# Attention maxima and exponentials of a fused Mamba and attention kernel: two heads per instruction, both quads' maxima ahead of both quads' exponentials, and Mamba's dense layers queued bank by bank

**Trace summary.** The page is one execution under the profiler, slowest core; times in us unless marked ns, Lnnn a source line. Parts: engine busy times, 40 slices in busy tenths (PEclk is TensorE's granted clock), DMA queues, the critical chain, the costliest instruction groups (busy, mean ns, idle before and its releaser), DMA issues. The chain is left out here.

```text
span 17934.0 us, 221069 instructions
## 1 busy us (share of the span) xinstructions
PE 13034.1 (73%) x62344; PEld 6101.8 (34%) x62344; DVE 11134.1 (62%) x15442; ACT 7872.2 (44%) x14938; POOL 3103.2 (17%) x2596
## 2 busy tenths in 40 slices
PE   5577777777777777777777777777777777777767
PEld 2333333333333333333333333333333333333332
DVE  6756666566665666655666656666556665566733
ACT  2344344443445434444344443444544445443434
POOL 2302122011220212211122110221202122021200
PEclk8788888888888888888888888888888888888888
DMA  1111111112111121111111111121111111111110
GB/s 40 51 32 33 50 38 49 25 32 51 37 46 30 31 48 37 48 36 34 36 37 50 38 33 34 36 54 36 35 36 34 51 38 47 26 32 49 38 38 15
DMA packets 378736, 691.91 MB, mean 39 GB/s; under 512 B 51888, under 2 KB 250544, under 8 KB 373760
## 3 DMA queue, kind: packets, MB, share of 16 engines
q1 hardware_dynamic: 377440, 676.42, 15.7%
HBM read 567.09 MB, written 106.46 MB: 38 GB/s over the span
## 5 line engine op out<-in xcount | busy, mean ns | idle before, releaser
L1219 DVE TENSOR_REDUCE max<-PS 128x1 f32<-128x384 f32 (+3 forms) x7776 | 4357.9, 606 | 4024.8 <-PE PS L781 3291.9
L997 ACT ACTIVATE big<-PS 128x384 f32<-128x384 f32 (+2 forms) x9216 | 3853.0, 479 | 4712.1 <-PE PS L806 3645.8
L781 PE MATMUL PS<-k_stack,big 128*128 128x384 bf16 (+2 forms) x9216 | 2725.7, 367 | 1522.4 <-DVE max L1219 831.1
L806 PE MATMUL PS<-big,k_stack 128*128 128x384 bf16 (+2 forms) x9216 | 2559.6, 351 | 793.3 <-ACT big L997 351.9
L1288 POOL TENSOR_TENSOR ring<-ring 128x768 f32<-128x768 f32 x1536 | 2800.7, 1823 | 1896.5 <-DVE ring L1140 1752.4
L890 ACT ACTIVATE ring<-delta,a_neg 128x384 f32<-128x384 f32 x3072 | 1718.8, 611 | 2652.7 <-DVE ring L1140 2627.1
L621 PE MATMUL PS<-ring,W 128*128 128x384 f32 x6144 | 2739.5, 574 | 46.1 <-DVE ring L1129 46.0
L1140 DVE TENSOR_TENSOR_SCAN ring<-ring,last 128x384 f32<-128x384 f32 x2048 | 2331.4, 1179 | 238.5 <-ACT ring L890 118.2
L825 PE MATMUL PS<-big,v_aug 128*32 128x384 f32 (+2 forms) x18432 | 2117.2, 532 | 385.2 <-ACT big L997 384.3
L1283 POOL COPY last<-ring 128x2 f32<-128x2 f32 x1024 | 210.1, 205 | 11559.8 <-DVE ring L1140 11559.8
L781 PEld LDWEIGHTS PS<-k_stack,big 128*128 128x128 bf16 x9216 | 884.3, 103 | 2992.0 <-DVE max L1219 1745.9
(11 more groups left out here) (174 smaller groups left out, 10771.6 us busy)
## 6 DMA issues: line engine op xcount, KB each, us to landing
ring<-c_dram SPq DMA_DIRECT2D x1536, 192.0 KB, 3.0
parts_dram<-parts SPq DMA_DIRECT2D x288, 288.0 KB, 2.1
k_stack<-parts_dram SPq DMA_DIRECT2D x576, 144.0 KB, 5.1
big<-parts_dram SPq DMA_DIRECT2D x576, 144.0 KB
big<-params SPq DMA_DIRECT2D x16, 3084.0 KB, 12.7
h_dram<-ring SPq DMA_DIRECT2D x16, 576.0 KB, 2.8
hA<-h_dram SPq DMA_DIRECT2D x16, 576.0 KB, 3.7
big<-zero_dram SPq DMA_DIRECT2D x32, 288.0 KB
```

What stands on the lines that cost most here:

```text
L781: x = mm(dst, q_stack[:, r, h + j, qb * P:(qb + 1) * P], k_stack[:, r, h + j, c * C3:c * C3 + cols], start=True, stop=not diag)
L806: x = mm(PS[:, base, s:C3], k_stack[:, r, h, kb * P:(kb + 1) * P], q_stack[:, r, h, qc * C3 + s:(qc + 1) * C3], start=True, stop=not diag)
L997: A(wts[:, n % 8, s:C3], PS[:, bank(step), s:C3], ACT.Exp, scale=HD ** -0.5).then_inc(S[READ[step]], 1)
L1219: reduce(max3[:, qb, h:h + n, c], PS[:, b0:b0 + n, 0:cols], AX.X, ALU.max).then_inc(S[READ[("max", q, i)]], 1)
```

**Starting point.**

| | before |
|---|---|
| time, median of 3 runs | 17928.46 us |
| profiled execution, its own time | 17935.83 us |
| span of that profile | 17934.0 us |
| TensorE matmul busy | 13034.1 us (73%) |
| VectorE busy | 11134.1 us (62%) |
| ScalarE busy | 7872.2 us (44%) |
| GpSimd busy | 3103.2 us (17%) |
| mean granted TensorE clock | 0.85 of full speed |

**Task.**

```python
h = concat([x @ W + pe, txt], axis=1)                 # 16 x 1152 x 128
# Mamba, two layers: 256 inner channels, 16 states each
xs = silu(conv4(h @ Wi_x) + cb); dt, B, C = split(xs @ Wx)
delta = softplus(dt @ Wdt + bdt)
state_t = exp(delta_t * A) * state_(t-1) + (delta_t * xs_t) * B_t
y_t = sum_n state_t * C_t + xs_t * Dsk
h = layernorm((y * silu(z)) @ Wo + h)
# the block: 8 heads of 16, chosen experts for two of the attentions
att(q, k, v) = softmax(q @ k.T * 16 ** -0.5) @ v       # 1152 x 1152 per head
temporal_out = xt + causal att(xt);  spatial_out = att(xn)
h = h + att(q from spatial_out, k and v from temporal_out) @ out_w.T
h = h + gelu(layernorm(h) @ w1.T) @ w2.T
```

**Change tried.** Scores are now handled two heads at a time everywhere: TensorE fills two banks, one VectorE instruction takes 768 columns to two maxima, and one ScalarE instruction takes the exponentials of two heads. The ring is two double banks in place of four single ones, also for steps that need one bank. For each attention the maxima of both quads come first, with nothing or with dense steps of Mamba and attention among them, and then the exponentials of both quads, with scan steps of Mamba among them. The seams between the parts of the attention and the pieces of Mamba move accordingly: no scan is woven into the maxima, and the H part of Mamba now ends before scan 24 of layer 0 where it ended before scan 18. Mamba's dense layers are emitted as three single-bank steps ("chunk"), so that attention steps can stand between the banks in TensorE's queue. The arithmetic is the same.

```diff
-PAIRED = (0, 4)
...
+CHUNKED = ("cen", "conv", "z", "dbc", "dt")
...
-    return order + [("affine", L), ("sum",)]
+    steps = []
+    for s in order + [("affine", L), ("sum",)]:
+        steps += [("chunk", s, c) for c in range(CH)] if s[0] in CHUNKED else [s]
+    return steps
...
-    return [(qc, kb, h) for qc in range(CH) for kb in range(3 * qc + 3 if a == TEMPORAL else NB) for h in range(4)]
...
-def heads_at_once(q):
-
-    return 2 if q in PAIRED else 1
...
-def max_units(q):
-    a, n = TURN[q // 2], heads_at_once(q)
-    return [(h, qb, c) for h in range(0, 4, n) for qb in range(NB) for c in range(qb // 3 + 1 if a == TEMPORAL else CH)]
+    return [(qc, kb, p) for qc in range(CH) for kb in range(3 * qc + 3 if a == TEMPORAL else NB) for p in range(2)]
...
+def max_units(a):
+    return [(p, qb, c) for p in range(2) for qb in range(NB) for c in range(qb // 3 + 1 if a == TEMPORAL else CH)]
...
-    def among(chain, q):
-
-        left = [k for k in range(len(max_units(q)))]
-        pairs = (len(left) - sum("max" in g for g in chain)) // 2
-        groups, given = [], 0
-        for c, g in enumerate(chain):
-            if "max" in g:
-                k = left.pop(0)
-                g = [(s, q, k) if s in ("max", "top") else s for s in g]
-            groups.append(g)
-            while given < pairs * (c + 1) // len(chain):
-                k = [left.pop(0), left.pop(0)]
-                groups.append([(w, q, i) for w in ("max", "top") for i in k])
-                given += 1
-        while left:
-            k = [left.pop(0) for _ in range(min(2, len(left)))]
-            groups.append([(w, q, i) for w in ("max", "top") for i in k])
-        return groups + [[("split", q)], [("turn", q, 0), ("rows", q, 0)], [("turn", q, 1), ("rows", q, 1)], [("rows_in", q)]]
+    def tops(q):
+
+        n = len(max_units(TURN[q // 2]))
+        return [[(w, q, i) for w in ("max", "top") for i in range(k, min(k + 2, n))] for k in range(0, n, 2)]
+
+    def rows(q):
+
+        return [[("split", q)], [("turn", q, 0), ("rows", q, 0)], [("turn", q, 1), ("rows", q, 1)], [("rows_in", q)]]
+
+    def mixed(groups, others):
+
+        steps, given = [], 0
+        for k, g in enumerate(groups):
+            steps += g
+            goal = len(others) * (k + 1) // len(groups)
+            steps += alone(others[given:goal])
+            given = goal
+        return steps
 
     def weights(q, groups):
 
         units = score_units(TURN[q // 2])
         steps, given = [], 0
         n = len(units) // 2
-        for m in range(n + 2):
+        for m in range(n + 1):
             if m < n:
                 steps += [("exp", q, 2 * m), ("exp", q, 2 * m + 1)]
             goal = len(groups) * (m + 1) // n
             for g in groups[given:goal]:
                 steps += [s for s in g if s not in ("max", "top")]
             given = max(given, goal)
-            if m % 2 == 0 and m > 0:
-                steps.append(("weigh", q, 2 * m - 4))
-                if m == n or units[2 * m][0] != units[2 * m - 4][0]:
-                    steps.append(("read", q, units[2 * m - 4][0]))
+            if m > 0:
+                steps.append(("weigh", q, 2 * m - 2))
+                if m == n or units[2 * m][0] != units[2 * m - 2][0]:
+                    steps.append(("read", q, units[2 * m - 2][0]))
         return steps
...
-    second = alone(among([], 0)) + weights(0, among(parts(SPATIAL, 1) + parts(SPATIAL, 0), 1))
-    second += [("stack", 2, 1), ("stack", 2, 0)]
-    second += weights(1, among(post(0), 2))
-    second += [("stack", 3, 1), ("stack", 3, 0)] + alone(values(SPATIAL))
-    second += weights(2, among(post(1) + out(TEMPORAL) + parts(CROSS, 1), 3))
-    third = [("stack", 4, 1)] + weights(3, post(2))
-    third += [("stack", 5, 1)] + alone(post(3) + out(SPATIAL) + parts(CROSS, 0)) + [("stack", 4, 0), ("stack", 5, 0)] + alone(values(CROSS))
-    fourth = alone(among([], 4)) + weights(4, among([], 5))
-    fifth = weights(5, post(4)) + [("mlp_weights",)] + alone(post(5) + out(CROSS)) + norm(5) + [("affine5",)]
+    t_tops = mixed(tops(0), []) + rows(0)[0] + mixed(tops(1), rows(0)[1:]) + rows(1)[0]
+    t_exps = weights(0, rows(1)[1:] + parts(SPATIAL, 1) + parts(SPATIAL, 0)) + [("stack", 2, 1), ("stack", 2, 0)]
+    t_exps += weights(1, post(0)) + [("stack", 3, 1), ("stack", 3, 0)]
+    s_tops = mixed(tops(2), post(1) + values(SPATIAL) + out(TEMPORAL)) + rows(2)[0] + mixed(tops(3), rows(2)[1:]) + rows(3)[0]
+    s_exps = weights(2, rows(3)[1:] + parts(CROSS, 1)) + [("stack", 4, 1)] + weights(3, post(2)) + [("stack", 5, 1)]
+    turn = alone(post(3) + out(SPATIAL) + parts(CROSS, 0)) + [("stack", 4, 0), ("stack", 5, 0)] + alone(values(CROSS))
+    c_tops = mixed(tops(4), []) + rows(4)[0] + mixed(tops(5), rows(4)[1:]) + rows(5)[0]
+    c_exps = weights(4, rows(5)[1:]) + weights(5, post(4)) + [("mlp_weights",)]
+    end = alone(post(5) + out(CROSS)) + norm(5) + [("affine5",)]
     for m in range(4):
         for x in range(2):
-            fifth += [("fc1", m, x), ("gelu", m, x)]
+            end += [("fc1", m, x), ("gelu", m, x)]
     for x in range(2):
-        fifth += [("fc2", x), ("result", x)]
-    return first, second, third, fourth, fifth + [("store",)]
...
-RING_BANKS = 4
...
-    if step[0] in ("exp", "lvar", "r1", "r2", "denom") or (step[0] == "max" and heads_at_once(step[1]) == 1):
-        return 1
-    return 2
...
+        USE[_s] = len(USE)
+FULL = {s: f"full{x % 2}" for s, x in USE.items()}
+READ = {s: f"read{x % 2}" for s, x in USE.items()}
...
-SPLIT = M_ORDER.index(("scan", 0, 18))
-DENSE = M_ORDER.index(("sums", 0))
-SECOND = M_ORDER.index(("scan", 1, 0))
-REST = M_ORDER.index(("scan", 1, 30))
-ENTRY = M_ORDER.index(("scan", 0, 0))
+def place(*step):
+    return M_ORDER.index(step)
+
+
+ENTRY = place("scan", 0, 0)
+SPLIT = place("scan", 0, 24)
 
 
 def beside(next_too):
 
-    a = [of("A", p) for p in A_PARTS]
-    order = woven(a[0], of("R", M_ORDER[SPLIT:DENSE]))
-    order += woven(a[1], of("R", M_ORDER[DENSE:SECOND]))
-    order += woven(a[2], of("R", M_ORDER[SECOND:REST]))
-    order += woven(a[3], of("R", M_ORDER[REST:]) + (of("H", M_ORDER[:ENTRY]) if next_too else []))
-    return order + (woven(a[4], of("H", M_ORDER[ENTRY:SPLIT])) if next_too else a[4])
+
+    first, t_tops, t_exps, s_tops, s_exps, turn, c_tops, c_exps, end = [of("A", p) for p in A_PARTS]
+    rest, head = of("R", M_ORDER), of("H", M_ORDER) if next_too else []
+    second = place("scan", 1, 0)
+    order = woven(first, rest[SPLIT:place("scan", 0, 40)]) + t_tops
+    order += woven(t_exps, rest[place("scan", 0, 40):place("sums", 0)])
+    order += woven(s_tops, rest[place("sums", 0):second])
+    order += woven(s_exps, rest[second:place("scan", 1, 27)])
+    order += woven(turn, rest[place("scan", 1, 27):place("sums", 1)])
+    order += woven(c_tops, rest[place("sums", 1):] + head[:ENTRY])
+    if not next_too:
+        return order + c_exps + end
+    order += woven(c_exps, head[ENTRY:place("scan", 0, 14)])
+    return order + woven(end, head[place("scan", 0, 14):SPLIT])
...
-        wts = big[:, 4 * T:4 * T + 8 * C3].rearrange("p (r t) -> p r t", r=8)
+        wts = big[:, 4 * T:4 * T + 8 * C3].rearrange("p (r i t) -> p r i t", r=4, i=2)
...
-            return RING0 + USE[step][0]
+            return RING0 + 2 * (USE[step] % 2)
...
-                def dense(pairs, rows=P):
-                    for c in range(CH):
-                        for i, (lhsT, rhs) in enumerate(pairs):
-                            x = mm(PS[0:rows, c, 0:C3], lhsT, rhs[:, c * C3:(c + 1) * C3], start=(i == 0), stop=(i == len(pairs) - 1))
+                def dense(pairs, c, rows=P):
+                    for i, (lhsT, rhs) in enumerate(pairs):
+                        x = mm(PS[0:rows, c, 0:C3], lhsT, rhs[:, c * C3:(c + 1) * C3], start=(i == 0), stop=(i == len(pairs) - 1))
...
-                        dense(terms).then_inc(S["m_full"], 1)
+                        x = dense(terms, c)
+                        if c == CH - 1:
+                            x.then_inc(S["m_full"], 1)
...
-                        h, qb, c = max_units(q)[i]
+                        p, qb, c = max_units(a)[i]
...
-                        for j in range(heads_at_once(q)):
+                        for j in range(2):
                             dst = PS[:, base + j, 0:cols]
-                            x = mm(dst, q_stack[:, r, h + j, qb * P:(qb + 1) * P], k_stack[:, r, h + j, c * C3:c * C3 + cols],
+                            x = mm(dst, q_stack[:, r, 2 * p + j, qb * P:(qb + 1) * P], k_stack[:, r, 2 * p + j, c * C3:c * C3 + cols],
                                    start=True, stop=not diag)
...
-                        x = mm(PS[:, base, s:C3], k_stack[:, r, h, kb * P:(kb + 1) * P],
-                               q_stack[:, r, h, qc * C3 + s:(qc + 1) * C3], start=True, stop=not diag)
-                        if diag:
```

(101 more changed lines are left out.)

67 lines of the change are left out of this document (19 added, 48 removed).

**Estimate beforehand.** No engine was taken to bound the whole span; TensorE's single queue holds both hand-overs, maxima with VectorE and exponentials with ScalarE. The terms summed to about 1,040 us per element against roughly 1,080: 17,400 us, range 16,750 to 18,150.

**Effect.** Run time went down by 4.5%.

| | before | after |
|---|---|---|
| time, median of 3 runs | 17928.46 us | 17132.62 us (17107.02 to 17135.19) |
| ratio | 1 | 0.9548, 95% interval 0.9527 to 0.957 |
| span of the profile | 17934.0 us | 17105.2 us |
| the loop body read below (first maximum of quad 0 to the next one) | 1099 us (8642 to 9741) | 1050 us (8227 to 9277) |
| mean of the 14 whole bodies of the trace | 1102 us | 1045 us |

The kernel is 4.5% faster, by 796 us, which is 50 us for each of 16 elements. The forecast was 17,400 us and 3%.

A forecast was written before the change was run, and what follows sets the result against it.

The forecast's parts named there:

- forecast of 3%: Whole kernel: about 1,040 us per element against roughly 1,080 before, 3% less; faster given 0.70.
- The sum: Per element: maxima, dense work, exponentials, scans, remaining stretches, starting up and draining, together about 1,040 us.
- VectorE and TensorE no longer alternate with ScalarE in one queue: TensorE's single queue, holding maxima and exponentials: separating them was a reason for 3% less; TensorE's wait for maxima was 51.6 us.
- stacks and rows land behind other work: TensorE's DMA waits: stacks and rows land behind another quad's work, a reason for 3% less; stacks' wait was 25.0 us.
- the gain of pairing: Maxima and exponentials, per element: 198 newly joined pairs save 30 us of VectorE, 288 pairs save 37 us of ScalarE.
- the dense work among the maxima: Stretches of maxima, per element: an estimated 75 us of dense work on VectorE, beside about 290 us for maxima.
- The exponentials' rate: Stretches of exponentials: 144 key blocks per element at TensorE's 1.8 us make 250 us.
- The exponential stretches with their scans: Per element: 250 us of exponentials at TensorE's pace, and some 75 for the 49 scans beside them.
- The projections, end and beginning: Remaining stretches, per element: 47 scans with norms, experts, projections and MLP, estimated at 280 to 300 us.
- starting up and draining: Added to the sum for one element: 60 us.
- The rival, a pair at 1.3 us in the maxima, 85 us more an element and 18,600 us,: Stretches of maxima: TensorE waits for VectorE, a pair takes 1.3 us not 1.0, about 18,600 us; slower given 0.24.

**Why the prediction was right, and which of its reasons were not.**

The direction held and the time, 17,132.62 us, lay inside the range of 16,750 to 18,150; the forecast of 3% was on the low side of 4.5%. The sum was nearly right for a cause that was only half right.

**The main cause is the place of Mamba's scans.** A scan step needs some 3.2 us of VectorE (1440.1 us for the products and 3463.6 for the scans, over 1,536 steps). Before, VectorE was busy only 217 of the 395 us in which the first three quads ran, and that stretch had no scans, while scans stood beside the cross maxima and beside the norms and projections, which need VectorE too. The kernel before with nothing changed but four seams of the weaving took 17486.71 us (ratio 0.9748), with a fifth seam 17412.16 us (0.9702): 2.5 to 3.0 of the 4.5 per cent. On average over 14 loop bodies, the 26 scans that the four seams moved cost 20 us a body where they went and had cost 50 us where they came from. TensorE's wait of the scans' broadcasts for VectorE follows the place of the scans more than the order: 1056.1 us before, 792.9 with the four seams moved, 897.0 in the changed kernel, and 1166.4 in the changed kernel with its scans put back. The Trainium skill, "Perfetto Trace Analysis", section Optimization Strategy, says that where the most contended engine changes over time, interleaving the stretches may help; this case agrees, with those 29 us a body.

**Failed step: "VectorE and TensorE no longer alternate with ScalarE in one queue", and stacks and rows land behind other work, so the body gets shorter.** The waits for stacks and rows did shrink, but alone that bought nothing: the changed kernel with its scans put back where they were took 17958.64 us (ratio 1.0002). There TensorE's wait for the stacks was 123.8 us and not 398.5 as before, and its wait for maxima 1487.6 us and not 831.1. The wait for rows, 242.8 us before, is 8.8 us in the changed kernel. In the changed kernel itself the wait for maxima is as long (1476.4 us), so it was not by shorter waits there that the time fell. In the last element, which has no Mamba beside it, the attention took 613 us before and 616 after. Separate stretches let VectorE and TensorE follow one another without ScalarE between them, but maxima and exponentials no longer overlap. That the two cancel is read from the whole; the parts were not measured one by one.

**What the new order is good for: it makes two heads per instruction pay, once the scans have moved.** In the new order with moved scans, taking the heads singly gave 0.9719 and in pairs 0.9548, so 1.7%: some 14 us a body in the stretches of maxima and 8 in those of exponentials. In the old order with moved scans, pairs of maxima made it worse, from 0.9748 to 1.0179: TensorE's wait of maxima for ScalarE went from 68.9 to 891.1 us. The reading is that a pair needs two banks free at once in a ring that exponentials use too. And with single heads the new order (0.9719) is no better than the old one (0.9702). So in these runs the remaining 1.5 to 2% came with order and pairs together, and with neither alone. Pairs of exponentials in the old order, and the ring of two double banks there, were not run. With the scans in their old place the same two gave nothing: on average over 14 bodies the first three quads took 385 us and not 396, but the cross maxima and quad 4's exponentials, which had 18 scans beside them, 306 us and not 287.

**Mis-sized term: the gain of pairing.** It was put at 154 ns a pair for VectorE (30 us an element for 198 pairs) and 129 ns for ScalarE (37 us for 288), by subtracting durations of single instructions. From before to after, VectorE's maxima fell from 4357.9 to 4033.0 us, 20 us an element or 103 ns a newly joined pair, and ScalarE's exponentials from 3853.0 to 3397.8, 28 us an element. Splitting all pairs of the changed kernel again cost 289 us of VectorE over 4,608 pairs, 63 ns each, and 254 us of ScalarE, 55 ns each; in a row, two single maxima take 0.970 us and a pair 0.928. A mean duration of one instruction holds time that overlaps with the next one. The Trainium skill, "Perfetto Trace Analysis", section Optimizing Scalar/DVE Operations, says that profiled latency is about twice the engine-busy overhead, because the rear half overlaps with the next instruction, and gives some 125 ns for VectorE on PSUM. The overlap is what the trace shows; what one instruction less saved here is 42 to 103 ns, and the measurement decides.

**Mis-sized term: the dense work among the maxima.** The maxima were put at 290 us an element and the dense work among them at 75, together 365; these stretches took 70 + 186 + 190 = 446. The pairs were not at fault: with no dense work among them, the last element's 108 cross pairs took 104.9 us, 0.97 each. That leaves some 446 - 288 x 0.97 = 167 us for the dense work, an estimate.

**Terms that held or cancelled.** The exponentials' rate was put at 1.8 us a key block and measured 1.81. The exponential stretches with their scans were put at 325 us and took 87 + 75 + 69 + 121 = 352. The projections, end and beginning were put at 280 to 300 us and took 81 + 171 = 252; starting up and draining at 60, where the span less 16 mean bodies of 1,045 us leaves 24 an element. So the sum of 1,040 us for an element that took 17,105 / 16 = 1,069 owes its closeness to errors of opposite sign. The 3% was luck as well: the sum holds 60 us for starting up and draining, and the 1,080 us that it was set against is the length of one loop body before, which holds none. The sum did place 49 scans under the exponentials; only the reason given for the gain was another.

**The rival, a pair at 1.3 us in the maxima, 85 us more an element and 18,600 us,** did not come: a pair took 0.97. A cost of nearly its size came all the same, the 81 us by which the dense work lengthened these stretches, and the shorter remaining stretches made up for it. The chunks of the dense layers are a side matter; without them the kernel took 17193.53 us (0.958 against 0.9548).

**What to carry to other kernels.**

When two programs are woven, count for every stretch how much of each engine is free, and put the work that needs an engine into the stretch that leaves it idle; try that first, as it may be a change of a few constants. Compare averages of many loop bodies, as two single ones can differ by 10 us of 1,100 with no change at all. Judge a wider instruction by many in a row, not by the difference of two mean durations, and give it an order in which nothing else competes for its banks. A wait that goes away is no gain until the engine behind it has been shown to have time.

**What was not expected of the hardware.**

Instructions in a row overlap on VectorE and ScalarE: single maxima of 384 columns have a mean of 550 ns, yet eight in a row took 3.88 us, 485 ns each; on ScalarE single exponentials of 384 columns have a mean of 502 ns, and eight in a row took 3.24 us, 405 ns each:

```profile
8501.70 3.24 ACT L989 ACTIVATE big<-PS 128x384 f32<-128x384 f32 x8 [0.28 <-PE PS L802]
```

TensorE's clock pays for the separation. In the stretches of maxima TensorE waits for VectorE again and again, and the granted clock there was 0.52, 0.72 and 0.70 of full speed, the first close to the lower of the two levels (1.2 of 2.4 GHz), against 0.95 to 0.98 among the exponentials. In the last element the score matmuls of the maxima took 376 ns on average before and 474 ns after, at a mean clock of 0.86 and 0.76 (before, and after):

```profile
L781 PE MATMUL PS<-k_stack,big 128*128 128x384 bf16 (+2 forms) x574 | 177.6, 376 | 59.1 <-DMA big<-parts_dram 30.1 <-DVE max L1219 16.3 <-DVE a_t L1196 2.7
```

```profile
L776 PE MATMUL PS<-k_stack,big 128*128 128x384 bf16 (+2 forms) x575 | 213.8, 474 | 66.8 <-DVE max L1209 46.3 <-DMA big<-parts_dram 12.4 <-DVE xt L1240 1.1
```

TensorE's busy time in those two stretches of 613 and 616 us rose from 467.0 to 518.9 us for the same work, so its share of busy time says less than its clock. In the last element's cross maxima, with almost nothing else in TensorE's queue, the granted clock was 0.50, the lower level, for all of the 104.9 us, and VectorE was busy 99.8 of them: there VectorE set the pace, and the lower clock cost little that shows. Dense matmuls among the maxima are another matter. One group of Mamba's took 693 ns on average after and 525 before (652 with the dense layers whole, so it is not mainly the chunks). How much of the kernel's time the clock takes, no run separates.
